# The decay reciprocal moved to ScalarE as ln and exp, two-bank products signalled bank by bank, a row maximum in two pieces, and new instruction orders

### Which function is being tuned?

```python
def state_space(x, A_log, WB, bB, WC, bC, Wd, bd, Wo, bo):
    A = -softplus(A_log)
    B_t = x @ WB.T + bB
    dA = exp(A * softplus(x @ Wd.T + bd))
    dB = (dA - 1.0) / (A + EPS) * B_t
    Ct = concatenate([ones, cumprod(dA, axis=1)[:, :-1]], axis=1)
    s = cumsum(dB / (Ct + EPS), axis=1)        # the decay reciprocal: 1 / (Ct + EPS)
    return (Ct * Ct * s) @ Wo.T + bo

def attention(q, wq, wk, wv, wo):
    scores = (q @ wq.T) @ (q @ wk.T).T / 4
    out = softmax(scores, axis=-1) @ (q @ wv.T)
    return out.transpose(0, 2, 1).reshape(B, S, D) @ wo.T

def feed_forward(x, ...):
    h = bitlinear(x, w_fc) + gate * (x @ v.T @ fast_b.T @ u.T)
    return bitlinear(maximum(h, 0.0) ** 2, w_proj)

x = x + ln(state_space(ln(x), ...)); x = x + ln(x_ffn(ln(x), ...))
x = x + ln(attention(ln(x), ...));   x = x + ln(feed_forward(ln(x), ...))
```

### What was edited?

The sum `ct + eps` and its reciprocal leave GpSimd and VectorE; ScalarE computes `exp(-ln(ct + eps))` in two operations. PE signals a new semaphore `S_half` after the first bank of each `ps_S` slot, and the readers for `G`, `fc` and the row maximum wait for it before they read the first bank. The maximum is taken as two reductions of 512 values, joined by the operation that also scales it. The order lists of all engines are new, the order of the weight loads included.

```diff
 PE_STEPS = steps("""
-    scores.0 scores.1 scores.2 pv.0 scores.3 scores.4 pv.1 l0_proj.0 scores.5 l0_proj.1 scores.6 wo.0 pv.2 pv.3
-    scores.7 pv.4 wo.1 pv.5 l0_out.0 l0_out.1 wo.2 l0_out.2 pv.6 l0_out.3 pv.7 f0_out.0 low.0 wo.3 f0_out.1 fc.0
-    fc.1 fc.2 f0_out.2 low.1 f0_out.3 fc.3 fc.4 fc.5 fc.6 fc.7 proj.0 proj.1 proj.2 proj.3 G.0 G.1 V.0 V.1
+    scores.0 scores.1 scores.2 scores.3 pv.0 pv.1 scores.4 l0_proj.0 scores.5 l0_proj.1 wo.0 scores.6 pv.2 pv.3
+    scores.7 pv.4 wo.1 pv.5 l0_out.0 l0_out.1 wo.2 pv.6 l0_out.2 l0_out.3 pv.7 low.0 wo.3 f0_out.0 fc.0 f0_out.1
+    fc.1 fc.2 f0_out.2 low.1 fc.3 f0_out.3 fc.4 fc.5 fc.6 fc.7 proj.0 proj.1 proj.2 proj.3 G.0 G.1 V.0 V.1
 """)
...
 ACT_STEPS = steps("""
...
-    l0_proj.0 scores.4 p_hi.4 l0_proj.1 abs.0 exp.0 ln.0 wo.0 a_yrs.0 dA.0 ct.0 pv.2 f1_xrs.0 scores.5 f1_hi.0
...
+    l0_proj.0 scores.4 pv.1 p_hi.4 l0_proj.1 wo.0 abs.0 a_yrs.0 scores.5 exp.0 ln.0 p_hi.5 pv.2 dA.0 ct.0 den.0
+    f1_xrs.0 rden.0 scores.6 pv.3 f1_hi.0 p_hi.6 pv.4 scores.7 wo.1 p_hi.7 a_yrs.1 pv.5 l0_out.0 l0_yrs.0
...
 DVE_STEPS = steps("""
...
-    scores.6 delta.0 cum.0 a_res.0 f1_stat.0 pv.2 num.0 rden.0 pv.3 z.0 scores.7 p_lo.5 s.0 pv.4 rinv.5 w.0
...
+    delta.0 rinv.3 cum.0 rinv.4 f1_stat.0 pv.2 num.0 p_lo.5 z.0 s.0 rinv.5 rinv.6 pv.3 scores.7 pv.4 w.0 f1_lo.0
...
 SP_FIRST = steps("""
-    w_vo.0 w_ssm.0 w_pr.0 w_fc.0 w_small.0 l0_tr.0 l0_tr.1 l0_tr.2 l0_tr.3 w_qk.0 w_wo.0 w_lin.0 f0_tr.0 f0_tr.1
+    w_small.0 w_ssm.0 w_fc.0 w_qk.0 w_lin.0 l0_tr.0 w_wo.0 l0_tr.1 l0_tr.2 l0_tr.3 w_vo.0 w_pr.0 f0_tr.0 f0_tr.1
     f0_tr.2 f0_tr.3 a_tr.0 a_tr.1 a_tr.2 a_tr.3 load.0
 """)
...
@@ in the PE block, the same for G, V and fc
                 if step == "scores":
                     S_wait(b, s, [("G", 0), ("G", 1)])
...
+                        if h == 0:
+                            last.then_inc(S_half, 1)
                     last.then_inc(S_full, 1)
@@ in the ScalarE block
+                if step == "den":
+                    act.wait_ge(ct_ready, b + 1)
+                    act.activation(den[:, :], ct[:, :], ACT.Ln, bias=ssm_eps[:, :]).then_inc(den_ready, 1)
+                if step == "rden":
+                    act.wait_ge(den_ready, b + 1)
+                    act.activation(den[:, :], den[:, :], ACT.Exp, scale=-1.0).then_inc(rden_ready, 1)
...
                 if step == "G":
-                    act.wait_ge(S_full, b * NS + S_USE[s] + 1)
                     for h in range(2):
+                        act.wait_ge((S_half, S_full)[h], b * NS + S_USE[s] + 1)
                         last = act.activation(query_order(HI, j, h), by_query(s, h), ACT.Copy)
                     last.then_inc(G_hi, 1)
...
                 if step == "fc":
-                    act.wait_ge(S_full, b * NS + S_USE[s] + 1)
...
                     for i in range(2):
                         f = 2 * fc_of(j)[1] + i
+                        act.wait_ge((S_half, S_full)[i], b * NS + S_USE[s] + 1)
                         last = act.activation(rl(j)[:, i * 512:(i + 1) * 512], S_bank(s)[:, i, :], ACT.Relu,
                                               scale=sc_rl[:, f:f + 1])
@@ in the VectorE block
-                if step == "rden":
-                    dve.wait_ge(den_ready, b + 1)
-                    dve.reciprocal(den[:, :], den[:, :]).then_inc(rden_ready, 1)
...
                 if step == "scores":
-                    dve.wait_ge(S_full, b * NS + S_USE[s] + 1)
-                    dve.tensor_reduce(nmax[:, j:j + 1], S_bank(s).rearrange("p a n -> p (a n)"), AX_X, ALU.max,
-                                      negate=True).then_inc(max_ready, 1)
+                    for h in range(2):
+                        dve.wait_ge((S_half, S_full)[h], b * NS + S_USE[s] + 1)
+                        last = dve.tensor_reduce(half_max[:, j, h:h + 1], S_bank(s)[:, h, :], AX_X, ALU.max, negate=True)
+                    last.then_inc(max_ready, 1)
                     dve.wait_ge(max_ready, b * 8 + j + 1)
-                    dve.tensor_scalar(nmax[:, j:j + 1], nmax[:, j:j + 1], c_qk[:, 0:1], None, ALU.mult) \
-                       .then_inc(nmax_ready, 1)
+                    dve.scalar_tensor_tensor(out=nmax[:, j:j + 1], in0=half_max[:, j, 0:1],
+                                             scalar=half_max[:, j, 1:2], in1=c_qk[:, 0:1], op0=ALU.min,
+                                             op1=ALU.mult).then_inc(nmax_ready, 1)
@@ in the GpSimd block
-                if step == "den":
-                    pool.wait_ge(ct_ready, b + 1)
-                    pool.tensor_tensor(den[:, :], ct[:, :], ssm_eps[:, 0:1].broadcast_to([P, H]), ALU.add) \
-                        .then_inc(den_ready, 1)
```

More of the change, by code:

```diff
@@ L36 @@
 PE_FIRST = steps("""
-    ssm_T.0 lin.0 l0_proj.0 l0_proj.1 qk.0 u_T.0 v_T.0 big_T.0 u_fast.0 big_B.0 l0_out.0 l0_out.1 fc_T.0
-    l0_out.2 fc_T.1 l0_out.3 pr_T.0 f0_out.0 pr_T.1 f0_out.1 pr_scales.0 f0_out.2 u_sum.0 f0_out.3 h_T.0 h_B.0
-    G.0 G.1 V.0 V.1
+    ssm_T.0 lin.0 qk.0 l0_proj.0 l0_proj.1 u_T.0 v_T.0 big_T.0 u_fast.0 big_B.0 l0_out.0 l0_out.1 l0_out.2
+    l0_out.3 f0_out.0 fc_T.0 fc_T.1 f0_out.1 pr_T.0 f0_out.2 f0_out.3 pr_T.1 pr_scales.0 u_sum.0 h_T.0 h_B.0 G.0
+    G.1 V.0 V.1
 """)
 PE_STEPS = steps("""
-    scores.0 scores.1 scores.2 pv.0 scores.3 scores.4 pv.1 l0_proj.0 scores.5 l0_proj.1 scores.6 wo.0 pv.2 pv.3
-    scores.7 pv.4 wo.1 pv.5 l0_out.0 l0_out.1 wo.2 l0_out.2 pv.6 l0_out.3 pv.7 f0_out.0 low.0 wo.3 f0_out.1 fc.0
-    fc.1 fc.2 f0_out.2 low.1 f0_out.3 fc.3 fc.4 fc.5 fc.6 fc.7 proj.0 proj.1 proj.2 proj.3 G.0 G.1 V.0 V.1
+    scores.0 scores.1 scores.2 scores.3 pv.0 pv.1 scores.4 l0_proj.0 scores.5 l0_proj.1 wo.0 scores.6 pv.2 pv.3
+    scores.7 pv.4 wo.1 pv.5 l0_out.0 l0_out.1 wo.2 pv.6 l0_out.2 l0_out.3 pv.7 low.0 wo.3 f0_out.0 fc.0 f0_out.1
+    fc.1 fc.2 f0_out.2 low.1 fc.3 f0_out.3 fc.4 fc.5 fc.6 fc.7 proj.0 proj.1 proj.2 proj.3 G.0 G.1 V.0 V.1
 """)
 PE_LAST = steps("""
-    scores.0 scores.1 scores.2 scores.3 pv.0 scores.4 pv.1 scores.5 wo.0 pv.2 scores.6 pv.3 pv.4 wo.1 scores.7
+    scores.0 scores.1 scores.2 scores.3 pv.0 pv.1 scores.4 wo.0 scores.5 pv.2 scores.6 pv.3 pv.4 wo.1 scores.7
     pv.5 wo.2 pv.6 pv.7 low.0 wo.3 fc.0 fc.1 fc.2 low.1 fc.3 fc.4 fc.5 fc.6 fc.7 proj.0 proj.1 proj.2 proj.3
@@ L50 @@
 ACT_FIRST = steps("""
[L51 to L55, removed]
@@ L56 @@
-    V.0 V.1
+    l0_hi.0 l0_hi.1 softplus_A.0 fc_sums.0 ssm_T.0 l0_hi.2 w_hi.0 l0_hi.3 lin.0 l0_proj.0 l0_proj.1 abs.0 exp.0
+    ln.0 pr_sums.0 dA.0 wo_scale.0 ct.0 qk.0 den.0 rden.0 u_T.0 w_hi.1 l0_out.0 l0_yrs.0 l0_out.1 w_hi.2
+    l0_yrs.1 f0_xrs.0 l0_out.2 f0_hi.0 w_hi.3 l0_yrs.2 v_T.0 f0_xrs.1 l0_out.3 f0_hi.1 l0_yrs.3 f0_xrs.2 f0_hi.2
+    u_fast.0 f0_out.0 fc_T.0 fc_T.1 f0_yrs.0 f0_xrs.3 f0_hi.3 f0_out.1 f0_yrs.1 a_xrs.0 f0_out.2 a_hi.0 f0_yrs.2
+    w_hi.4 a_xrs.1 pr_T.0 f0_out.3 a_xrs.2 a_hi.1 pr_T.1 f0_yrs.3 a_hi.2 pr_scales.0 u_sum.0 a_xrs.3 a_hi.3 G.0
@@ L57 @@
+    G.1 V.0 V.1
 """)
 ACT_STEPS = steps("""
-    scores.0 p_hi.0 l0_hi.0 scores.1 l0_hi.1 p_hi.1 scores.2 p_hi.2 l0_hi.2 l0_hi.3 scores.3 pv.0 pv.1 p_hi.3
-    l0_proj.0 scores.4 p_hi.4 l0_proj.1 abs.0 exp.0 ln.0 wo.0 a_yrs.0 dA.0 ct.0 pv.2 f1_xrs.0 scores.5 f1_hi.0
-    pv.3 scores.6 p_hi.5 pv.4 wo.1 p_hi.6 scores.7 a_yrs.1 p_hi.7 pv.5 l0_out.0 l0_yrs.0 l0_out.1 f1_xrs.1
-    l0_yrs.1 wo.2 f0_xrs.0 f0_hi.0 f1_hi.1 a_yrs.2 f0_xrs.1 l0_out.2 pv.6 l0_yrs.2 f0_hi.1 l0_out.3 f1_xrs.2
-    l0_yrs.3 f1_hi.2 pv.7 f0_out.0 f0_xrs.2 f0_yrs.0 low.0 f0_hi.2 wo.3 f0_xrs.3 a_yrs.3 f0_out.1 f0_hi.3
@@ L64 @@
-    f0_yrs.1 f1_xrs.3 fc.0 f1_hi.3 sq.0 fc.1 sq_hi.0 a_xrs.0 f0_out.2 sq_hi.1 a_hi.0 low.1 fc.2 f0_yrs.2 sq.2
-    f0_out.3 fc.3 sq_hi.2 fc.4 sq_hi.3 fc.5 sq.4 f0_yrs.3 sq_hi.4 fc.6 sq_hi.5 fc.7 sq.6 sq_hi.6 sq_hi.7 a_xrs.1
-    a_hi.1 a_xrs.2 a_hi.2 a_xrs.3 a_hi.3 f1_norm_y.0 G.0 G.1 f1_norm_y.1 V.0 V.1 f1_norm_y.2 f1_norm_y.3
+    scores.0 p_hi.0 scores.1 p_hi.1 l0_hi.0 l0_hi.1 scores.2 l0_hi.2 p_hi.2 l0_hi.3 scores.3 pv.0 p_hi.3
+    l0_proj.0 scores.4 pv.1 p_hi.4 l0_proj.1 wo.0 abs.0 a_yrs.0 scores.5 exp.0 ln.0 p_hi.5 pv.2 dA.0 ct.0 den.0
@@ new lines @@
+    f1_xrs.0 rden.0 scores.6 pv.3 f1_hi.0 p_hi.6 pv.4 scores.7 wo.1 p_hi.7 a_yrs.1 pv.5 l0_out.0 l0_yrs.0
+    l0_out.1 f1_xrs.1 wo.2 l0_yrs.1 f1_hi.1 f0_xrs.0 a_yrs.2 pv.6 f0_hi.0 l0_out.2 l0_out.3 l0_yrs.2 f0_xrs.1
+    l0_yrs.3 f0_hi.1 pv.7 f0_xrs.2 f1_xrs.2 low.0 f1_hi.2 wo.3 f0_hi.2 f0_out.0 a_yrs.3 f0_xrs.3 f0_yrs.0
+    f0_hi.3 fc.0 f1_xrs.3 sq.0 f1_hi.3 fc.1 f0_out.1 sq_hi.0 fc.2 sq_hi.1 f0_out.2 f0_yrs.1 low.1 a_xrs.0 sq.2
+    a_hi.0 fc.3 sq_hi.2 f0_yrs.2 fc.4 sq_hi.3 sq.4 fc.5 sq_hi.4 fc.6 f0_out.3 sq_hi.5 fc.7 sq.6 f0_yrs.3 sq_hi.6
@@ L67 @@
+    sq_hi.7 a_xrs.1 a_xrs.2 a_hi.1 a_hi.2 a_xrs.3 a_hi.3 f1_norm_y.0 G.0 G.1 f1_norm_y.1 V.0 f1_norm_y.2 V.1
+    f1_norm_y.3
 """)
 ACT_LAST = steps("""
[L69 to L72, removed]
+    scores.0 p_hi.0 scores.1 p_hi.1 scores.2 pv.0 p_hi.2 scores.3 p_hi.3 pv.1 wo.0 scores.4 a_yrs.0 p_hi.4
@@ L73 @@
```

(56 more changed lines are left out.)

### What did one profiled run look like?

The page is one execution under the profiler, slowest core; times in us unless marked ns, Lnnn a source line. Parts: engine busy times, 40 slices in busy tenths (PEclk is TensorE's granted clock), DMA queues, the critical chain, the costliest instruction groups (busy, mean ns, idle before and its releaser), DMA issues.

```text
span 531.7 us, 9080 instructions
## 1 busy us (share of the span) xinstructions
PE 458.2 (86%) x2940; PEld 302.5 (57%) x2940; DVE 421.6 (79%) x1014; ACT 383.2 (72%) x901; POOL 112.5 (21%) x188
## 2 busy tenths in 40 slices
PE   0619948898899999799899999898999999998993
PEld 0315734455675586457765675566755865775372
DVE  7689983797998785999997858989988856766562
ACT  4635971478799975678899946797999656665962
POOL 4460000110001324400002336100013251000246
PEclk9965586999999999999999999999999999999997
DMA  7600333185584133393553052754741315653202
GB/s 299 147 0 0 61 74 105 29 134 91 89 137 80 21 64 117 91 182 65 103 101 74 1 138 82 146 105 88 134 79 20 60 39 118 107 113 62 38 1 79
DMA packets 139648, 46.14 MB, mean 87 GB/s; under 512 B 135677, under 2 KB 135870, under 8 KB 139358
## 3 DMA queue, kind: packets, MB, share of 16 engines
q1 hardware_dynamic: 139614, 45.77, 41.3%
HBM read 8.00 MB, written 4.19 MB: 23 GB/s over the span
## 4 chain that ended last, share of the span: by engine, by line
PE 40%; DVE 28%; ACT 14%; issue 9%; DMA 5%; POOL 2%; SPq 2%; POOLq 0%; ACTq 0%; DVEq 0%
PE ps_S L635 21%; PE ps_T L635 9%; PE ps_T L756 4%; PE ps_F L635 3%; DVE r L1470 3%; ACT r L1030 2%; DMA pT<-p_part 2%; PE ps_T L760 2%; DVE xin L1329 2%; DVE pre L1373 2%; DVE p_part L1428 2%; DVE xn_f L1312 2%; ACT pr L1020 2%; DVE nmax L1443 2%; DVE xn_f L1320 1%
## 5 line engine op out<-in xcount | busy, mean ns | idle before, releaser
L635 PE MATMUL ps_S<-xT_a,gT 128*128 128x512 f16 x384 | 86.8, 379 | 3.1 <-ACT pr L980 3.1
L756 PE MATMUL ps_T<-vv,pT 128*128 128x256 f16 x512 | 61.3, 273 | 10.5 <-DMA pT<-p_part 5.0
L635 PE MATMUL ps_S<-xT_b,t_fc 128*128 128x512 f16 x256 | 65.7, 378 | 2.7 <-DVE tT L1439 2.6
L1558 POOL TENSOR_TENSOR pr<-pr 128x1024 f32<-128x1024 f32 x12 | 23.2, 1930 | 202.5 <-ACT pr L1020 202.5
L635 PEld LDWEIGHTS ps_S<-xT_a,gT 128*128 128x128 f16 x384 | 36.6, 98 | 47.1 <-ACT pr L980 5.4
L756 PEld LDWEIGHTS ps_T<-vv,pT 128*128 128x128 f16 x512 | 49.1, 98 | 22.7 <-DMA pT<-p_part 6.4
L635 PE MATMUL ps_T<-t_pr,r 128*128 128x256 f16 x512 | 57.1, 273 | 0.7 <-DVE r L1470 0.7
L635 PEld LDWEIGHTS ps_T<-t_pr,r 128*128 128x128 f16 x512 | 49.8, 98 | 8.3 <-DVE r L1470 1.6
L980 ACT ACTIVATE pr<-ps_S,nmax,c_qk 128x1024 f32<-128x1024 f32 x32 | 38.5, 1203 | 18.4 <-DVE nmax L1446 18.3
L1443 DVE TENSOR_REDUCE nmax<-ps_S 128x1 f32<-128x1024 f32 x32 | 38.9, 1217 | 8.6 <-PE ps_S L635 8.6
L635 PEld LDWEIGHTS ps_S<-xT_b,t_fc 128*128 128x128 f16 x256 | 24.4, 97 | 33.2 <-issue 1.7
(11 more groups left out here) (253 smaller groups left out, 997.8 us busy)
## 6 DMA issues: line engine op xcount, KB each, us to landing
xin<-in_x SPq DMA_DIRECT2D x8, 512.0 KB, 3.9
out<-xb SPq DMA_DIRECT2D x16, 256.0 KB, 2.3
r<-in_pr_w SPq DMA_DIRECT2D x1, 1024.0 KB, 8.5
...
pT<-p_part SPq DMA_TRANSPOSE x64, 3.3
...
xT_f<-xn_f SPq DMA_TRANSPOSE x32, 3.3
...
```

What stands on the lines that cost most here:

```text
L635: last = pe.matmul(dst, lhsT, rhs, start=(n == 0), stop=(n == len(terms) - 1))
L756: pe.matmul(out, pT[:, j % 2, HI, q, :], vv[:, r, q, :], start=(q == 0 and r == HI), stop=False)
L1558: pool.tensor_tensor(rl(j), rl(j), rl(j), ALU.mult) \
```

### What were the times without the change?

| | before |
|---|---|
| time, median of 3 | 531.4 us (531.06 to 533.25) |
| profiled execution, time and span | 533.59 us, 531.7 us |
| PE busy / weight loads | 458.2 us (86%) / 302.5 us (57%) |
| DVE busy | 421.6 us (79%) |
| ACT busy | 383.2 us (72%) |
| POOL busy | 112.5 us (21%) |
| chain that ended last | PE 40%, DVE 28%, ACT 14%, issue 9%, DMA 5% |
| the reciprocal (L1373) in that chain | 2% of the span |
| granted TensorE clock, mean | 0.949 of full speed |

### What happened to the run time?

The kernel now needs 1.7% less time.

| | before | after |
|---|---|---|
| time, median | 531.93 us (531.06 to 533.25) | 523.21 us (522.88 to 523.69) |
| profiled span | 531.7 us | 521.9 us |
| PE / DVE / ACT busy | 458.2 / 421.6 / 383.2 us | 456.1 / 414.2 / 386.9 us |

The ratio is 0.9829, 95% interval 0.9811 to 0.9848: 1.7% faster, with 522.5 us forecast.

The account below looks back on a forecast made before the run. PE was taken to bound the loop. Reciprocal 8 us, signals and maximum 2, orders 1 make 11 off before what shifts back to PE waits; 9 counted, forecast 522.5 us, range 514.5 to 530.

Parts of the forecast that it names:

- the four gains: Reciprocal in the three loop turns 2 us each, reciprocal in the first list 2, signals and maximum 2 net, orders 1.
- What bounds the loop: In the running loop PE is tightest, busy 93.7 us of 100, DVE 86.7; at most some 6 us per 100 winnable.
- That nearly all of the reciprocal lies on the path: Reciprocal holds 2% of the span in the last-ending chain, 10.6 of its 13.4 us; worth 2 us per loop turn.
- The first stage: First list, before the loop: PE busy 61 us and DVE 77 of 100; moving the reciprocal gives about 2 us.
- The cost on ScalarE: Two ACT operations like the 0.63 us one, about 1.26 us; ACT, at 81%, has room for them.
- The new orders: New order lists of the engines, mostly in the first 100 us: counted as 1 us.
- The half signals and the split maximum: ACT's 18.3 us wait for the maximum could give 7, 2 counted; extra reductions cost DVE 3 us over 32 tiles.
- The case against: ACT's list with `ct`, `den`, `rden` delays exponentials and PSUM releases: 1.5 us per turn, 536 us; chance of slower 0.07.

Follow-up runs that it names:

- a second kernel with the same first list: Kernel before with only the reciprocal moved to ScalarE, its two loop operations placed behind the exponential of scores.5; 528.14 us, ratio 0.992.

### Why the time came out as forecast, and the steps that did not

The forecast was 522.5 us, and 523.21 us was measured (531.93 us before). The total was right; of the four gains that it was added up from, none was, and they missed in both directions.

**Main cause.** The gain has two parts of about the same size. One, 4.9 us before the first attention matmul, comes from the reciprocal: moved alone it gave 4.7 us there (3.8 us in a second kernel with the same first list, which is how far two executions differ in this stage), the new orders alone 0.1 us. The other, 5.6 us over the three turns of the loop, comes mostly from the reciprocal and the new orders together. Counted over the three turns, moving the reciprocal alone made them 1.3 us longer as first placed on ScalarE and 1.8 us shorter, 1.5 of it in the first turn, when placed better; the new orders alone, with the reciprocal kept on VectorE right behind `num`, the one place that was tried, made them 9.2 us longer; both together made them 4.4 us shorter, and with the half signals 5.6. In total times: reciprocal alone 0.995 of the time before, orders alone 1.0226, both 0.9845, all 0.9829.

**What bounds the loop.** The forecast said that PE is tightest, with at most some 6 us in 100 to be won. This held: in the changed kernel PE is busy for 106.4 us of the third turn of 111.4 us, before for 106.2 of 112.7 us.

**That nearly all of the reciprocal lies on the path.** This was read off its 2% share of the chain that ended last, and the step failed for the loop. The forecast took it to be worth 2 us in each turn once removed. Removed alone it was worth 0.0 to 0.2 us in turns two and three at best, and its 3.34 us turned up as waits of VectorE for ScalarE: 3.2 us in the third turn, where there were none before. In an engine with a fixed order the next operation in the list has a producer of its own. The next one here was the low part of an attention tile, pv.3, and ScalarE started the high part of it 38.3 us into the turn instead of 36.9 us, as the two new operations now stood ahead of it there. So VectorE, 3.3 us less loaded, reached that tile 0.3 us earlier than before.

The share of the chain pointed at the wrong stage as well. Pieces of the kernel before, from its first stage and from its third turn:

```profile
31.35 1.21 POOL pre L1547
32.56 0.02 issue
32.58 0.07 DVE pre L1373
32.65 3.21 issue
```

```profile
359.12 3.26 DVE pre L1373
```

The 2% are the three pieces of 3.26 us in the loop, 9.8 us; moving the reciprocal alone won at best 1.8 us of them. The fourth reciprocal stands in the chain with 0.07 us under its name, and with 3.21 us more as "issue"; this one gave about 4 us.

**The first stage.** The forecast gave 2 us there; it was 4.7. Nothing else filled the hole: with the reciprocal moved, the product behind VectorE's maxima of the weights (`big`) starts at 34.93 us instead of 38.90, and the rest of the stage follows 4 us earlier. The two timelines of PE, before and with the reciprocal moved alone:

```profile
38.90 0.37 PE L535 MATMUL ps_T<-ident,big 128*4 128x128 f32 x1 [9.47 <-DVE big L1188]
```

```profile
34.93 0.38 PE L535 MATMUL ps_T<-ident,big 128*4 128x128 f32 x1 [5.93 <-DVE big L1194]
```

PE had stood idle for 9.47 us there until VectorE was done, so the 3.35 us of the reciprocal and the 0.93 us for which VectorE had waited for GpSimd's sum came back nearly in full: 4.0 us by the first product of the attention's `G`. The other 0.7 us is the clock: this product's 24 matmuls took 7.43 us instead of 8.20 us in a stage whose granted clock (60 to 100 us) was 0.87 instead of 0.77 of full speed. That part is no steady gain: in the whole changed kernel the same product took 8.29 us.

**The cost on ScalarE.** The forecast took two operations at 0.63 us, 1.26 us; they took 0.72 and 0.61 us, 1.33 us. By the Trainium skill, ScalarE: Activation LUTs, "Rules for kernel authors", an operation whose bias is a column operand is to be budgeted at about 0.3 us and 0.83 ns for each element, which makes an estimate of 0.72 us for 512. The trace agrees for the logarithm, which has such a bias (0.722 us); the exponential has none and took 0.61 us. By the Trainium skill, ScalarE: Activation LUTs, "Table sets", exp and ln are in one set, so that changing between them needs no load. The trace agrees in so far as the exponential starts 0.75 us after the logarithm that takes 0.71 us (30.20 and 30.95 us).

**The new orders.** The forecast gave them 1 us, mostly in the first 100 us. They were worth 3 to 5 us more than that, and mostly in the loop. On top of the moved reciprocal they took 5.9 us (530.04 to 524.16 us), or 4.0 us (from 528.14 us) where the two steps stood better on ScalarE; the traces place 0.4 and 1.3 us of that in the first stage (the product of `G` starts at 77.6 or 77.7 us instead of 78.6 to 79.1 us), and the rest in the loop. With the reciprocal left on VectorE, in the one place that was tried, they cost 11 us, so a value of their own is not shown. All lists were changed at once, and which of them does it was not separated; what the trace shows is that VectorE now runs `z` and the scan right behind `num`, ahead of the next attention tile. In the changed kernel's third turn that piece has no wait longer than 0.1 us:

```profile
350.39 0.69 DVE L1385 SCALAR_TENSOR_TENSOR bt<-ab,bt 128x512 f32<-128x512 f32 x1
350.99 1.22 DVE L1441 TENSOR_TENSOR p_part<-pr,p_part 128x1024 f16<-128x1024 f32 x1
352.32 0.69 DVE L1390 TENSOR_TENSOR bt<-bt,pre 128x512 f32<-128x512 f32 x1
353.05 1.23 DVE L1393 TENSOR_TENSOR_SCAN delta<-ones_n,bt 128x512 f32<-128x512 f32 x1
```

These are `num`, the low part of a softmax tile, `z` and the scan: `pre` (from ScalarE) is used 1.9 us after `num` started, with one useful operation between. Before, the reciprocal alone took 3.34 us in that place.

**The half signals and the split maximum.** The forecast counted 2 us net. Taking them out of the changed kernel cost 0.95 us in the medians, with overlapping intervals, and 0.4 us in the spans; with the old orders they were worth 0.6 us (530.04 to 529.42 us), again with overlapping intervals. All of these point the same way, and none of them is clear of noise.

The cost was taken too low: 3 us of VectorE were counted, and it was 5.7 (414.2 us busy against 408.5 without them). The two reductions cost what was assumed, 2.3 us more in all, or 0.07 us for each of 32 tiles. The operation that joins the two maxima was counted as nothing, and it cost 3.4 us more than the plain scaling that it replaced (10.3 against 6.9 us): 29 of the 32 took 0.22 us, as before, but three took 1.3 us, the first one of the second turn, of the third and of the last list. VectorE and then GpSimd at the first of these places in the changed kernel:

```profile
206.03 1.32 DVE L1460 SCALAR_TENSOR_TENSOR nmax<-half_max,c_qk 128x1 f32<-128x1 f32 x1
```

```profile
206.07 1.26 POOL L1573 TENSOR_TENSOR xb<-xb,xn_b 128x512 f32<-128x512 f32 x1 [1.20 <-ACT xn_b L1021]
```

The joining operation, on 128 values, ends with GpSimd's addition. ScalarE's first exponential of the second turn then starts 5.4 us into the turn, against 5.2 us with whole slots, and that of the last list at 5.1 against 4.3 us; in the first turn, where GpSimd adds nothing there, it is 4.0 against 4.3 us, in favour of the signals. That agrees with where the spans won and lost (1.0 us won in the first turn, 0.5 us lost in the last list). A kernel that keeps the signals and moves this addition away was not run.

Of ScalarE's waits for the maximum, 18.3 us before, 16.4 us were left in the changed kernel, and 15.8 us with whole slots and one maximum: the two pieces took nothing off these waits.

**The case against.** The strongest way to slower was that ScalarE's list, with `den` and `rden` between softmax steps, delays exponentials and PSUM releases. This mechanism is real: with the two steps ahead of pv.2 and scores.5 PE waited 1.12 us for an exponential that it had not waited for, and with them behind scores.5 that wait was gone and the turns were 3.1 us shorter, 1.9 us in the medians (530.04 to 528.14 us). The changed kernel puts the exponential of scores.5 ahead of both.

**Sum.** 2 (first stage) + 6 (loop, reciprocal) + 2 (signals) + 1 (orders) - 2 was forecast. Measured in the spans: 4.9 (first stage) + 5.6 (loop) - 0.7 (last list) = 9.8, or 8.7 in the medians. The total was met by luck: a first stage and orders that were sized too small made up for a reciprocal that gives the loop next to nothing by itself, and for signals that won 1 us at most.
